# Attention scores with the low part of the queries as 64-row products on the two row halves, one row block at a time

## What was changed

The scores of a row block (128 query rows, 2048 keys) are made in one go in all four banks: four products of qhi over all 128 rows, then four products of qlo over 64 rows each. The product of qlo with the low part of the keys is no longer computed. So that consecutive qlo products lie on different row halves, the high part of the keys alternates between the halves by chunks of 512 keys. In the loop, one call for a row block replaces two calls for its pieces; the call for the first row block of block j+2, of which one piece stood ahead of turn 7, now stands behind it.

```diff
@@ -249,6 +249,12 @@
 RAW_SLOT = (0, 0, 1, 2, 0, 1)
 
 
+def half_of(chunk, part):
+
+    first = (chunk + part) % 2 * HD
+    return slice(first, first + HD)
+
+
 def tiles_to(c):
 
     return sum(4 if of_context else 2 for of_context, _ in ORDER[:c])
@@ -364,7 +370,7 @@
                                                   bank[a * HD:(a + 1) * HD, :], ACT.Copy)
                 elif n < 2:
                     for a in range(2):
-                        last = act.activation(ks[0:HD, 2 * n + a, col:col + CH],
+                        last = act.activation(ks[half_of(ORDER[c][1], 0), 2 * n + a, col:col + CH],
                                               bank[a * HD:(a + 1) * HD, :], ACT.Copy)
                 else:
                     t = col // P + 2 * (n - 2)
@@ -386,8 +392,9 @@
                                                      f32(qhi[0:HD, 2 * n + a, cols]), ALU.subtract)
                 elif n < 2:
                     for a in range(2):
-                        last = dve.tensor_tensor(ks[HD:P, 2 * n + a, cols], bank[a * HD:(a + 1) * HD, :],
-                                                 f32(ks[0:HD, 2 * n + a, cols]), ALU.subtract)
+                        last = dve.tensor_tensor(ks[half_of(ORDER[c][1], 1), 2 * n + a, cols],
+                                                 bank[a * HD:(a + 1) * HD, :],
+                                                 f32(ks[half_of(ORDER[c][1], 0), 2 * n + a, cols]), ALU.subtract)
                 else:
                     t = col // P + 2 * (n - 2)
                     last = dve.tensor_tensor(vs[:, t:t + 2, :, HD:P],
@@ -654,21 +661,26 @@
                                              for w, x in parts for k in range(KT)])
                     last.then_inc(tile_done, 1)
 
-            def score(it, j, k):
+            def score(it, j, nt):
 
                 if not 0 <= j < BLOCKS:
                     return
-                nb, h, nt, c = j // HALF, j % HALF, k // 2, k % 2
-
-                pe.wait_ge(maxed, it * QK + 4 * j + k + 1)
+                nb, h = j // HALF, j % HALF
                 row = nb * NB + nt * P
-                for q in (qhi, qlo):
+                for c in range(2):
+
+                    pe.wait_ge(maxed, it * QK + 4 * j + 2 * nt + c + 1)
                     for m in range(2):
                         col = (2 * c + m) * CH
-                        last = pe.matmul(ps[:, SB + 2 * (k % 2) + m, :], q[:, h, row:row + P],
-                                         ks[:, h, col:col + CH], start=q is qhi, stop=q is qlo,
+                        pe.matmul(ps[:, SB + 2 * c + m, :], qhi[:, h, row:row + P], ks[:, h, col:col + CH],
+                                  start=True, stop=False, skip_group_check=True)
+                for c in range(2):
+                    for m in range(2):
+                        col, group = (2 * c + m) * CH, half_of(m, 0)
+                        last = pe.matmul(ps[:, SB + 2 * c + m, :], qlo[group, h, row:row + P],
+                                         ks[group, h, col:col + CH], start=False, stop=True,
                                          skip_group_check=True)
-                last.then_inc(scored, 1)
+                    last.then_inc(scored, 1)
 
             def turn(it, j, d):
 
@@ -717,7 +729,6 @@
 
                 pe.wait_ge(tile_lo, 4 + it * TILES + TILES - 2)
                 score(it, 0, 0)
-                score(it, 0, 1)
                 project(it, CHUNKS - 1, 3, 4)
 
                 for j in range(-1, BLOCKS + 1):
@@ -726,8 +737,7 @@
                     for d in (0, 1, 2):
                         turn(it, j, d)
                         weigh(it, j - 1, d + 5)
-                    score(it, j + 1, 2)
-                    score(it, j + 1, 3)
+                    score(it, j + 1, 1)
                     turn(it, j, 3)
                     turn(it, j, 4)
                     weigh(it, j, 0)
@@ -736,9 +746,8 @@
                     weigh(it, j, 2)
                     turn(it, j, 6)
                     weigh(it, j, 3)
+                    turn(it, j, 7)
                     score(it, j + 2, 0)
-                    turn(it, j, 7)
-                    score(it, j + 2, 1)
                     weigh(it, j, 4)
 
 
```

## The program it belongs to

```python
q = (layernorm(x) @ Wq).reshape(B, N, H, D).transpose(0, 2, 1, 3)
kv = (context @ Wkv).reshape(B, M, 2, H, D).transpose(2, 0, 3, 1, 4)
k, v = (kv[0], kv[1])
attn = jnp.einsum('bhnd,bhmd->bhnm', q, k) * SCALE
attn = jnp.where(mask[:, None, :, :], attn, -jnp.inf)
attn = jax.nn.softmax(attn, axis=-1)
out = jnp.einsum('bhnm,bhmd->bhnd', attn, v)
```

## The kernel as it stood

| what | before |
|---|---|
| time, median of 3 runs (lowest to highest) | 2809.8 us (2807.15 to 2810.98) |
| the profiled execution: its time, its span | 2810.36 us, 2808.7 us |
| TensorE matmul (PE), busy | 2497.6 us (89%) |
| TensorE weight load (PEld), busy | 2204.3 us (78%) |
| VectorE (DVE), busy | 2091.1 us (74%) |
| ScalarE (ACT), busy | 1781.1 us (63%) |
| scores, products with qhi and with qlo (L668), busy | 329.7 us and 318.4 us, 1024 products each |
| turns (L688) | 593.0 us, 4096 products |

### One profiled run, no edit

One profiled execution on the slowest core, in us unless ns is written; L12 is line 12 of the kernel. 1 busy time (PEld: TensorE's weight loads), 2 busy tenths in 40 slices (PEclk: granted clock), 3 DMA queues, 4 the chain that ended last, 5 costly groups with the idle time before them and its releaser, 6 DMA issues. The chain is left out here.

```text
span 2808.7 us, 49431 instructions
## 1 busy us (share of the span) xinstructions
PE 2497.6 (89%) x15554; PEld 2204.3 (78%) x15554; DVE 2091.1 (74%) x3898; ACT 1781.1 (63%) x3184; POOL 524.7 (19%) x549
## 2 busy tenths in 40 slices
PE   2799999999999999999999999999858860499998
PEld 2689889988988998898898899889746740388886
DVE  5589779968978996897898799789758868642232
ACT  3478768867877886887788688778735542111110
POOL 0013102211220221222022122112112210421110
PEclk7799999999999999999999999999979985699999
DMA  8421212122120212213110221221143522201100
GB/s 318 157 74 25 71 35 81 20 93 76 25 79 25 85 17 91 82 21 96 60 37 14 88 84 21 94 69 29 29 173 120 179 84 97 79 16 45 46 30 16
DMA packets 113562, 202.38 MB, mean 72 GB/s; under 512 B 30336, under 2 KB 42144, under 8 KB 110112
## 3 DMA queue, kind: packets, MB, share of 16 engines
q1 hardware_dynamic: 99552, 163.52, 18.1%
q0 software_dynamic: 8960, 21.02, 2.7%
q10 hardware_dynamic: 4800, 14.68, 1.3%
HBM read 154.96 MB, written 44.22 MB: 71 GB/s over the span
## 5 line engine op out<-in xcount | busy, mean ns | idle before, releaser
L591 DVE TENSOR_TENSOR b_ptlo<-b_ps,b_pthi 128x512 fp32r<-128x512 f32 x1024 | 661.0, 686 | 79.7 <-ACT b_pthi L524 71.3
L524 ACT ACTIVATE b_pthi<-b_ps 128x512 fp32r<-128x512 f32 x1024 | 596.1, 598 | 140.1 <-PE b_ps L688 112.0
L688 PE MATMUL b_ps<-ident,b_probs 128*128 128x128 f32 x4096 | 593.0, 273 | 5.4 <-DVE b_ptlo L591 3.3
L703 PE MATMUL b_ps<-b_pthi,b_vs 128*128 128x256 f32 x2048 | 587.1, 312 | 7.4 <-DVE b_ptlo L591 7.4
L513 ACT ACTIVATE b_probs<-b_probs,b_lowest 128x1024 f32<-128x1024 f32 x512 | 585.0, 1143 | 9.7 <-DVE b_lowest L578 9.7
L703 PE MATMUL b_ps<-b_ptlo,b_vs 128*128 128x256 f32 x2048 | 521.1, 280 | 0.0
L688 PEld LDWEIGHTS b_ps<-ident,b_probs 128*128 128x128 f32 x4096 | 473.9, 140 | 44.2 <-DVE b_ptlo L591 8.6
L703 PEld LDWEIGHTS b_ps<-b_pthi,b_vs 128*128 128x128 f32 x2048 | 386.1, 189 | 17.1 <-DVE b_ptlo L591 10.7
L703 PEld LDWEIGHTS b_ps<-b_ptlo,b_vs 128*128 128x128 f32 x2048 | 388.2, 190 | 5.2
L578 DVE CUSTOM_DVE_ANT_0 b_probs<-b_ps,b_mask_add,b_lowest 128x1024 f32<-128x1024 f32 x256 | 327.7, 1280 | 38.1 <-DVE b_lowest L578 35.7
L668 PE MATMUL b_ps<-b_ks,b_qhi 128*128 128x512 f32 x1024 | 329.7, 403 | 8.6 <-DVE b_lowest L578 8.6
(11 more groups left out here) (176 smaller groups left out, 3683.6 us busy)
## 6 DMA issues: line engine op xcount, KB each, us to landing
raw<-ctxT SPq DMA_DIRECT2D x18, 1024.0 KB, 5.9
b_mask_in<-mask SPq DMA_DIRECT2D x64, 256.0 KB, 3.8
b_raw<-ctxT SPq DMA_DIRECT2D x16, 1024.0 KB, 7.0
w_hi_heads<-w_split SPq DMA_DIRECT2D x8, 1536.0 KB, 11.3
w_lo_heads<-w_split SPq DMA_DIRECT2D x8, 1536.0 KB, 14.4
c_o_raw<-attT SPq DMA_DIRECT2D x10, 1024.0 KB, 7.8
a_xin<-x SPq DMA_DIRECT2D x8, 1024.0 KB, 6.6
xnT<-a_xt ACTq DMA_DIRECT2D x8, 1024.0 KB, 4.2
```

The source lines that it names most:

```text
L524: act.activation(pthi[:, g % RING, :], ps[:, TB + g % TBANKS, :], ACT.Copy).then_inc(pt_hi, 1)
L591: dve.tensor_tensor(ptlo[:, g % RING, :], ps[:, TB + g % TBANKS, :], f32(pthi[:, g % RING, :]), ALU.subtract).then_inc(pt_lo, 1)
L688: last = pe.transpose(ps[:, TB + g % TBANKS, m * NB + nt * P:m * NB + (nt + 1) * P], probs[:, j % 2 * NT + nt, col:col + P], ident[:, :])
L703: last = pe.matmul(ps[:, OB, 0:NB], vs[:, 2 * d + m, j % HALF, :], pt[:, v % RING, m * NB:(m + 1) * NB], start=(d == 0 and m == 0 and pt i ...
```

## Timing with the edit

The edit cost 2.2% of the run time.

The changed kernel takes 2873.1 us (median of 4 runs, 2870.64 to 2876.47) against 2809.39 us in the same comparison. The ratio is 1.0225, 95% interval 1.0209 to 1.0241: about 64 us, or 2.2%, slower.

The account below looks back on a forecast made before the run. It took a ring of waits through VectorE, TensorE and ScalarE, not TensorE's sum, to set the 11.00 us block; about 0.25 us lost in each of 128 blocks gave 32 us, hence 2842 us, range 2795 to 2900.

Parts of the forecast that it names:

- the scores filled the wait of turn 7: Attention loop: the first 0.92 us of score(j+2, 0) filled turn 7's wait for subtraction 4; moved behind it, that wait stays empty.
- This ring, not TensorE's sum, sets the 11.00 us: Attention block: subtraction 4, turn 7, ScalarE's copy and subtraction 7, waiting on one another, set the 11.00 us.
- A row block saves 0.46 us: Scores on TensorE: if two 64-row products run at the same time, 0.46 us saved a row block, 0.92 a block; chance 0.7.
- the prediction had 0.46 us: TensorE's lateness for the turns behind turn 7: 0.92 us moved less 0.46 us saved.
- About 0.25 us a block: Loss expected on VectorE: at least 0.12 us, about 0.25 with the cost of switching row halves; 32 us over 128 blocks.
- The way into VectorE: Late turns feed ScalarE's copies 0 to 2, exponential and copy 3 (0.34 us slack), then subtraction 3 (none); at least 0.12 us arrives.

## Looking back

### Why the prediction was right, and where its steps were not

The time (2873.1 us) lies in the range of 2795 to 2900 us and on the side that was forecast, but the loss is twice the one forecast (64 us instead of 32), and two readings of the profile were wrong. That a loss of twice the forecast still lies in the range is owed to the range's width. The direction rests on a step that was right; it comes first below.

**The main cause: turn 7 was put ahead of the scores that kept TensorE at work while the bank of turn 7 was not yet free.** The prediction said that the scores filled the wait of turn 7 for VectorE's subtraction 4, and that the move leaves this wait empty. That was right. With that one line moved in the kernel before, and nothing else, the time went from 2813.05 to 2876.48 us (ratio 1.0226). With the four qhi products of the changed kernel put back ahead of turn 7, and all else as changed, it was 2812.41 us (ratio 0.9998, 0.9986 to 1.001). In the changed kernel TensorE idles 0.40 and 0.31 us ahead of turn 7 in two blocks one after the other, until VectorE's subtraction has freed the bank. Turn 7, the scores, the turns behind them, ScalarE's copy and VectorE's subtraction then form a loop of about 11.4 us a block, longer than TensorE's own work (busy 11.02 us a block).

**"This ring, not TensorE's sum, sets the 11.00 us": wrong.** Before, TensorE was busy in 43.73 of 43.73 us of four blocks, and its turns were idle for 5.4 us in the whole kernel, at the starts and ends of passes. Its sum set the pace. Two runs show it. With less work on TensorE and no wait (the qhi products put back ahead of turn 7) a block fell to 10.81 us. With more (64-row products in the old order) it rose to 46.21 / 4 = 11.55 us, TensorE full in both. The reading came from the one block of the pass in which VectorE's subtraction 4 itself starts 0.30 us late, and there the weight load of turn 7 waits 0.28 us; the matmul shows no idle time, as the products ahead of it still ran, and the delay lengthens this block and the next by 0.14 us in all. In a typical block turn 7 had no wait, and VectorE waited 0.56 us for what came of it.

**"A row block saves 0.46 us" if the two halves run at the same time: they do, but it saves 0.16 us.** Where two 64-row products stand alone between full ones, both are over in 0.49 us at a mean of 493 ns each, so they run side by side; the four of a row block of the changed kernel are over in 0.73 us. But the first weight load for 64 rows comes after 0.36 us in which none runs, with no other engine named, and the next one for full rows after 0.36 us again: 1.66 us a row block against 1.82 us with full rows. The Trainium skill, "TensorEngine Tiling (Array Packing)", section Key Properties, says that different tiles can load weights and multiply in parallel and that a change of the tiling mode drains TensorE. The trace agrees with the first by the two products in 0.49 us, and the two waits of 0.36 us fit the second.

A switch there and back cost about 0.3 us: 1.66 us less 1.37 us, which is six steps of 0.228 us, the step of a full product (1.82 / 8). Together with the move, weigh 4 came 2.19 us after turn 7 instead of 1.43 us (1006.54 to 1007.97 in one block of the kernel before), 0.76 us late where the prediction had 0.46 us.

**"About 0.25 us a block": mis-sized, 0.435 us measured** (10.93 to 11.37 us, the mean of four blocks). The prediction took 0.12 us from its sum and put the rest down to the switching of row halves, for which it had no row. Of the 60.2 us that the attention grew, 51.5 us lie inside the passes and 8.7 us between them.

**The way into VectorE: partly right.** The prediction had the lateness pass through the exponential, eat ScalarE's slack of 0.34 us before copy 3, and reach subtraction 3. Copy 3 and subtraction 3 do lie on the loop. But the 0.34 us were a wait of ScalarE for TensorE's turn 3, so they take nothing off a TensorE that is itself late, and the subtraction 0.46 - 0.34 = 0.12 us had no ground. After the change copy 3 still waited 0.24 us for turn 3. The scores of the second row block and turn 3 themselves came late. VectorE's minimum waits 0.36 us for these scores in the same block, a wait that was not foreseen.

**How the parts add up.** With the moved line alone: +63 us. With the whole new order, four banks in one go, and full rows: +78 us (2890.99 us). With the 64-row products on top, the change as it is: +64 us. So the 64-row products gave back 14 us by these differences (18 us by the two times, 2890.99 and 2873.1), and the whole new order cost about 14 us beyond the moved line. That cost is not in the blocks in the middle of a pass: four of them took 46.07 us with the moved line alone and with the whole new order and full rows. It fits the start of a pass, where VectorE's minimum waits 0.39, 0.20 and 1.44 us for scores in the first pass with the whole new order and full rows, and not at all with the moved line alone. That the four banks in one go cause these waits is not shown: no run had them alone. That the changed kernel ends where the moved line alone ends is a coincidence of the two.

### What to carry to other kernels

Before a product is moved past a step that waits for another engine, look at what stands in that wait: the filler is worth its time there, and a saving elsewhere does not pay for it once a loop through the other engines sets the pace. Whether an engine sets the pace is to be read from a window of several blocks in the middle of the loop, from whether it is idle at all (here 0 of 43.73 us), and not from one wait in one block: the block read here was the one in sixteen with a late start on VectorE. A block with such a delay is a test by itself: 0.30 us late cost 0.14 us where TensorE set the pace and 0.36 us where the loop did. A wait of a later engine for a late one is no slack against that lateness. Two 64-row products on the two row halves do run side by side, but here they paid only with more of them in a row: four between two switches won 0.16 us, two between two switches lost 0.08 us.

### What the runs showed of the hardware that was not expected

Leaving out a quarter of the products' rows did not always make TensorE finish sooner: a row block of scores took 1.82 us with eight full products, 1.66 us with four full and four 64-row products in one switch there and back, and 2.07 us with the same products in two. The cost shows on the weight loads, as 0.36 us of "issue" ahead of the first 64-row load and 0.24 to 0.36 us ahead of the next full-row load, where the qlo loads of the kernel before waited 42.2 / 1024 = 0.04 us each.
